# Loading y during the last attention steps, sharing W1 blocks between two token tiles, and a shorter router

## The edit

The first two tiles of y are loaded in steps 64 to 67 of attention, two quarter tiles a step, into the places of Wq and of x's transposed tiles; the W1 blocks move to the places that come free last. The first tile's y is combined ahead of the router's chain, the second's behind it. The order of units becomes a list `U1`: tiles 0 and 1 take blocks 0 to 7 in turn, then each its blocks 8 to 15; tiles 6 and 7 are interleaved over ten blocks. The router works on 128 partitions, with one reduction by a matmul of ones and no detour over ScalarE and GpSimd. At most two gathers of W1 are in flight, not four. The first group of the second stage reads W2 blocks as they land, before all are combined.

```diff
-    wraw = bvw(0, 128, 32768)
-    wblk = wraw.rearrange("p (j x) -> p j x", x=2048)
+    wblk = [bvw(28672 + 4096 * j if j < 7 else 86016 + 4096 * (j - 7), 128, 2048)
+            for j in range(16)]
-    buf = [114688, 143360]
+    buf = [57344, 0]
...
+    U1 = [(k, j) for j in range(8) for k in (0, 1)]
+    U1 += [(k, j) for k in (0, 1) for j in range(8, 16)]
+    U1 += [(k, j) for k in range(2, 6) for j in range(16)]
+    U1 += [(6, j) for j in range(6)]
+    for j in range(10):
+        U1 += [(7, j), (6, j + 6)]
+    U1 += [(7, j) for j in range(10, 16)]
+    POS = {kj: u for u, kj in enumerate(U1)}
...
+        def ldy(k, r):
+            if k >= 2:
+                sp.wait_ge(s_p[3], POS[k - 2, 15] + 1)
+            sp.dma_start_transpose(
+                out=yraw[k % 2][:, :, r * 256:(r + 1) * 256],
+                in_=y_scr[k * TOKP + r * 256:k * TOKP + (r + 1) * 256, :]
+            ).then_inc(s_ldy[k % 2], 16)
...
+            if T == 2 * NG + NH:
+                sp.wait_ge(s_c[0][3], 2 * NG + NH)
+                for b in range(2):
+                    sp.wait_ge(s_yst[b], 16 * 4)
+            if 0 <= T - 2 * NG - NH < 4:
+                for r in range(2):
+                    ldy((T - 2 * NG - NH) // 2, 2 * (T % 2) + r)
...
-        sp.wait_ge(s_pj, 4 * NH)
-        ldy(0)
-        ldy(1)
...
+        for step in range(4):
+            y_combine(0, step)
+        prod = dsc[:, 0:64].rearrange("p (e c) -> p e c", c=8)
+        dve.wait_ge(s_rpe, 1)
+        c = mark(dve.tensor_copy(dsc[:, 64:72], PF[:, 0:8]))
+        for e in range(8):
+            i_r = dve.tensor_tensor(prod[:, e, :], wrc[:, e * 8:e * 8 + 8], dsc[:, 64:72],
+                                    ALU.mult)
+        dve.reduce_sum(dsc[:, 72:80], prod, axis=AXX).then_inc(s_rdve, 1)
+        dve.wait_ge(s_rpe, 2)
...
+        for step in range(4):
+            y_combine(1, step)
...
                 h_relu(q, 0, 0, s_h11)
-                if q + 1 < 16:
-                    w1_combine(q + 1)
+                for j in range(1, 16):
+                    if q == POS[0, j] - 1:
+                        w1_combine(j)
...
+                for j in range(16):
+                    if q == POS[NTP - 1, j] + 4:
+                        w2_combine(j)
...
-        pe.matmul(PF[0:8, 0:512], ones8[:, :], ysum[:, 0:512], start=True, stop=True)
-        pe.matmul(PF[0:8, 512:1024], ones8[:, :], ysum[:, 512:1024],
-                  start=True, stop=True).then_inc(s_rpe, 1)
+        for c in range(8):
+            i_r = pe.matmul(PF[:, c:c + 1], ysum[:, c * 128:(c + 1) * 128], onesf[:, 0:1],
+                            start=(c == 0), stop=True, skip_group_check=True)
+        i_r.then_inc(s_rpe, 1)
...
-                    pe.wait_ge(s_w2comb, 16)
+                    pe.wait_ge(s_ldh1[0], 16)
+                    group2w(bX[0], True, h4[:, :, 0, 0:128], slice(0, 512), s_q[1], 0, 15,
+                            landed=True)
+                    group2w(bZ[0], True, h4[:, :, 1, 0:128], slice(1024, 1536), s_q[2], 0, 15)
...
         for j in range(1, 16):
-            if j >= 4:
-                pool.wait_ge(s_gw1[j % 4], 16 * (j // 4))
+            if j == 1:
+                pool.wait_ge(s_gw1[0], 16)
+            else:
+                pool.wait_ge(s_gw1[(j - 2) % 4], 16 * ((j - 2) // 4 + 1))
             gather_w(w1_d, j, s_gw1[j % 4])
...
-            pool.wait_ge(s_p[3], NU1 - 15 + j)
+            pool.wait_ge(s_p[3], POS[NTP - 1, j] + 1)
             gather_w(w2_d, j, s_gw2[j % 4])
```

More of the change, by code:

```diff
@@ L48, in build_program @@
     wkf_d = nc.dram_tensor("wkf", [128, 2 * FD], F32, kind="ExternalInput")
-    wrt_d = nc.dram_tensor("wrt", [NEXP, D], F32, kind="ExternalInput")
-    br_d = nc.dram_tensor("br", [1, NEXP], F32, kind="ExternalInput")
+    wrc_d = nc.dram_tensor("wrc", [128, 64], F32, kind="ExternalInput")
+    br_d = nc.dram_tensor("br", [128, NEXP], F32, kind="ExternalInput")
     w1_d = nc.dram_tensor("w1", [NEXP * NPAIR * 128, 2048], F32, kind="ExternalInput")
@@ L75, in build_program @@
     wkf = sb("wkf_s", [128, 2 * FD], BF16)
-    eyef = sb("eyef_s", [128, 128], F32)
     bqc = sb("bqc", [128, 8], F32)
     bkc = sb("bkc", [128, 8], F32)
-    ones_row = sb("ones_row", [1, 128], BF16)
     iotap = sb("iotap_s", [128, 1], F32)
-    rowc = sb("rowc_s", [1, 16], F32)
-    dsc = sb("dsc", [128, 64], F32)
+    rowc = sb("rowc_s", [128, NEXP], F32)
+    brep = sb("brep_s", [128, NEXP], F32)
+    dsc = sb("dsc", [128, 112], F32)
     b1sel = sb("b1sel", [128, 32], F32)
@@ L140, in build_program @@
     ysum = fv(180480, 128, D)
-    wr8_sb = fv(184576, 8, D)
     bvrep = fv(188800, 128, H * 65)
-    prod8 = fv(188800, 8, 1040)
+    onesf = fv(188800, 128, 128)
+    wrc = fv(189312, 128, 64)
     cfix = fv(192960, 128, 260)
     bprep = fv(194000, 128, D)
-    wraw = bvw(0, 128, 32768)
-    wblk = wraw.rearrange("p (j x) -> p j x", x=2048)
-    w1b = wraw.rearrange("p (j dc f) -> p j dc f", dc=8, f=256)
-    wcb = [bvw(65536 + 16384 * i, 128, 8192) for i in range(3)]
+    wblk = [bvw(28672 + 4096 * j if j < 7 else 86016 + 4096 * (j - 7), 128, 2048)
+            for j in range(16)]
+    w1b = [w.rearrange("p (dc f) -> p dc f", f=256) for w in wblk]
+    wcb = [bvw(122880 + 16384 * i, 128, 8192) for i in range(3)]
     w1s2, w1s3, w1s4 = [w.rearrange("p (j dc f) -> p j dc f", dc=4, f=128) for w in wcb]
     w2t2, w2t3, w2t4 = [w.rearrange("p (j c) -> p j c", c=512) for w in wcb]
-    buf = [114688, 143360]
+    buf = [57344, 0]
     yraw = [bvw(o, 128, 8192).rearrange("p (dc t) -> p dc t", t=TOKP) for o in buf]
@@ L310, in sp_prog @@
         ldxA(2)
-        sp.dma_start(out=eyef[:], in_=eyef_d[:, :]).then_inc(s_const, 16)
+        sp.dma_start(out=brep[:], in_=br_d[:, :]).then_inc(s_const, 16)
         sp.dma_start(out=iotap[:], in_=iota_d[:, :]).then_inc(s_const, 16)
-        sp.dma_start(out=rowc[0:1, :], in_=rowc_d[:, :]).then_inc(s_const, 16)
+        sp.dma_start(out=rowc[:], in_=rowc_d[:, :]).then_inc(s_const, 16)
         sp.dma_start(out=bqc[:], in_=bq_d.rearrange("(c p) -> p c", p=128),
@@ L379, in sp_prog @@
                 sp.wait_ge(s_ctxf, 8)
-                sp.dma_start(out=wr8_sb, in_=wrt_d[:, :]).then_inc(s_wr, 16)
-                sp.dma_start(out=dsc[0:1, 40:48], in_=br_d[:, :]).then_inc(s_wr, 16)
+                sp.dma_start(out=wrc, in_=wrc_d[:, :]).then_inc(s_wr, 16)
             if 0 <= T - 37 < NH:
                 y_store(T - 37)
+            if T == 2 * NG + NH:
[5 more added lines that the diff above has]
+                    ldy((T - 2 * NG - NH) // 2, 2 * (T % 2) + r)
             if 0 <= T - 36 < NH:
                 x1_store(T - 36)
[L387 to L394, removed]
         for b in range(2):
@@ L398, in sp_prog @@
             sp.wait_ge(s_x1st[b], 16 * (NH // 2))
-        sp.wait_ge(s_pj, 4 * NH)
-        ldy(0)
-        ldy(1)
         def hstored(g):
-            last = 16 * (g // 4) + 15
+            last = POS[g // 4, 15]
             for r in range(3):
@@ L409, in ldh0 @@
             if g == 0:
-                sp.wait_ge(s_p[3], 16 * (NTP - 1))
+                sp.wait_ge(s_p[3], POS[NTP - 2, 15] + 1)
             elif g == 1:
@@ L436, in sp_prog @@
         for u in range(NU1):
[L437 to L440, removed]
+            k, j = U1[u]
+            for kn in range(2, NTP):
+                if u in (POS[kn - 2, 15], POS[kn - 2, 15] + 1):
+                    for r in range(2):
+                        ldy(kn, 2 * (u - POS[kn - 2, 15]) + r)
+            if u == POS[NTP - 2, 15] + 1:
                 ldh0(0)
@@ L551, in act_prog @@
             if q < NU1:
-                f0 = 2 * (q % 16)
+                f0 = 2 * U1[q][1]
                 act.wait_ge(s_p[1], q + 1)
@@ L559, in act_prog @@
                 u = q - 1
-                f1 = 2 * (u % 16) + 1
+                f1 = 2 * U1[u][1] + 1
                 act.wait_ge(s_p[4], u + 1)
@@ L847, in dve_prog @@
[L847 to L894, removed]
@@ L912, in y_combine @@
             i_c.then_inc(s_ycomb, 1)
+        for step in range(4):
+            y_combine(0, step)
+        prod = dsc[:, 0:64].rearrange("p (e c) -> p e c", c=8)
+        dve.wait_ge(s_wr, 16)
+        dve.wait_ge(s_rpe, 1)
+        c = mark(dve.tensor_copy(dsc[:, 64:72], PF[:, 0:8]))
+        dve.wait_ge(s_d, c)
+        for e in range(8):
+            i_r = dve.tensor_tensor(prod[:, e, :], wrc[:, e * 8:e * 8 + 8], dsc[:, 64:72],
+                                    ALU.mult)
+        c = mark(i_r)
@@ new lines, in dve_prog @@
+        dve.wait_ge(s_d, c)
+        dve.reduce_sum(dsc[:, 72:80], prod, axis=AXX).then_inc(s_rdve, 1)
+        dve.wait_ge(s_rpe, 2)
+        c = mark(dve.scalar_tensor_tensor(dsc[:, 80:88], PC[0][:, 0:8], 1.0 / SEQ, brep[:, :],
+                                          ALU.mult, ALU.add))
+        dve.wait_ge(s_d, c)
+        c = mark(dve.reduce_max(dsc[:, 104:105], dsc[:, 80:88], axis=AXX))
+        dve.wait_ge(s_d, c)
```

(139 more changed lines are left out.)

29 lines of the change are left out of this document (4 added, 25 removed).

## What the kernel has to compute

```python
x1 = x + attn(layernorm(x))              # 16 heads, 256 exp features each
y  = layernorm(x1)
scores = y.mean(over tokens) @ Wr + br   # 8 experts
e  = argmax(scores)
h  = relu(y @ W1[e] + b1[e])             # 1024 -> 4096
out = x1 + h @ W2[e] + b2[e]             # 4096 -> 1024
```

## The kernel as it stood

| | us |
|---|---|
| time, median of three runs | 3075.02 (3073.74 to 3080.13) |
| time of the profiled execution | 3074.6 |
| its span, slowest core (all: 3032.2 to 3073.0) | 3073.0 |
| TensorE busy | 2733.5 (89%) |
| TensorE busy in 1400 to 1420 / 1420 to 1440 / 1440 to 1460 | 0.32 / 6.22 / 18.07 |
| in 1460 to 1500 / 1500 to 1520 | 0 / 11.46 |
| in 1600 to 2200 | 597.07 |
| in 2220 to 2240 / 2240 to 2260 / 2260 to 2280 / 2280 to 2300 | 18.56 / 12.07 / 12.61 / 9.52 |
| granted TensorE clock in 1480 to 1500 / 2240 to 2260 | 0.50 / 0.74 |
| first gather of W1 issued | 1405.6 |

### Its profile

The page is one execution under the profiler, slowest core; times in us unless marked ns, Lnnn a source line. Parts: engine busy times, 40 slices in busy tenths (PEclk is TensorE's granted clock), DMA queues, the critical chain, the costliest instruction groups (busy, mean ns, idle before and its releaser), DMA issues.

```text
span 3073.0 us, 54223 instructions; the slowest of 8 cores (3032.2 to 3073.0 us)
## 1 busy us (share of the span) xinstructions
PE 2733.5 (89%) x17982; PEld 1520.4 (49%) x18310; DVE 1532.7 (50%) x3099; ACT 1141.6 (37%) x1542; POOL 548.7 (18%) x300
## 2 busy tenths in 40 slices
PE   1899999978888888873399999999969999999999
PEld 1566666656666666641144444444424444444444
DVE  3656565545565555553265544555644333333333
ACT  1566666655555555551144444444410000000000
POOL 1111111003444443442000000000121211112211
PEclk9999999999999999996699999999989999999999
DMA  9655555355767667659633444334774544555443
GB/s 185 166 131 131 131 134 143 104 108 151 199 186 197 182 182 195 171 160 129 117 100 101 117 114 114 102 105 110 152 177 165 178 165 164 177 185 177 173 165 123
DMA packets 346000, 458.49 MB, mean 149 GB/s; under 512 B 209772, under 2 KB 275708, under 8 KB 333444
## 3 DMA queue, kind: packets, MB, share of 16 engines
q1 hardware_dynamic: 327284, 395.47, 47.0%
q0 software_dynamic: 9232, 25.97, 5.2%
q10 hardware_dynamic: 9216, 33.56, 2.7%
HBM read 249.69 MB, written 180.36 MB: 140 GB/s over the span
## 4 chain that ended last, share of the span: by engine, by line
PE 77%; DVE 6%; issue 5%; ACT 5%; SPq 4%; DMA 2%; DVEq 0%; ACTq 0%; POOL 0%; POOLq 0%
PE pc L1257 21%; PE pc L1219 20%; PE pc L1158 9%; PE pc L1150 5%; PE pc L1176 5%; ACT arena L487 4%; PE pa L1257 3%; PE pa L1219 3%; PE pf L1046 3%; SPq L391 3%; PE pf L1088 3%; DMA hscr<-arena 2%; PE pa L1108 1%; PE pa L1067 1%; DVE bnst L609 1%
## 5 line engine op out<-in xcount | busy, mean ns | idle before, releaser
L1219 PE MATMUL pc<-arena 128*128 128x512 bf16 x3010 | 684.6, 381 | 94.3 <-DVE arena L893 50.8
L1257 PE MATMUL pc<-arena 128*128 128x512 bf16 x3010 | 668.3, 381 | 21.2 <-DVE arena L937 12.6
L487 ACT ACTIVATE arena<-pf 128x1024 bf16<-128x1024 f32 x512 | 523.7, 1023 | 362.3 <-PE pf L1088 197.6
L1219 PEld LDWEIGHTS pc<-arena 128*128 128x128 bf16 x3072 | 300.5, 98 | 457.3 <-issue 98.0
L1158 PE MATMUL pc<-arena 128*128 128x256 bf16 x3584 | 436.8, 274 | 65.9 <-DVE arena L639 65.0
L1257 PEld LDWEIGHTS pc<-arena 128*128 128x128 bf16 x3072 | 300.8, 98 | 383.8 <-issue 23.5
L1158 PEld LDWEIGHTS pc<-arena 128*128 128x128 bf16 x3584 | 351.8, 98 | 137.3 <-issue 69.4
L998 DVE SCALAR_TENSOR_TENSOR arena<-pc,arena 128x512 f32<-128x512 f32 x192 | 132.8, 691 | 433.4 <-PE pc L1257 420.3
L917 DVE SCALAR_TENSOR_TENSOR arena<-pc,arena 128x512 bf16<-128x512 f32 x256 | 176.8, 691 | 275.2 <-ACT arena L576 157.5
L1382 POOL TENSOR_TENSOR arena<-arena,ctxT 128x1024 f32<-128x1024 f32 x64 | 150.8, 2376 | 611.3 <-DMA arena<-x1scr 611.3
L1176 PE MATMUL pc<-arena 128*128 128x512 bf16 x934 | 231.0, 379 | 6.0 <-DMA arena<-arena 1.3
(11 more groups left out here) (110 smaller groups left out, 2577.3 us busy)
## 6 DMA issues: line engine op xcount, KB each, us to landing
arena<-x SPq DMA_DIRECT2D x64, 1024.0 KB, 7.3
hscr<-arena SPq DMA_DIRECT2D x128, 512.0 KB, 2.9
arena<-hscr SPq DMA_DIRECT2D x64, 1024.0 KB, 5.6
x1scr<-arena SPq DMA_DIRECT2D x32, 1024.0 KB, 4.3
arena<-x1scr SPq DMA_DIRECT2D x32, 1024.0 KB, 9.3
out<-arena ACTq DMA_DIRECT2D x64, 512.0 KB, 4.4
xqscr<-arena SPq DMA_DIRECT2D x16, 1792.0 KB, 8.8
arena<-xqscr SPq DMA_DIRECT2D x16, 1792.0 KB, 11.3
```

Source lines behind the costliest of these rows:

```text
L487: act.activation(qk[f % 4], PF[:, :], AF.Exp).then_inc(s_exp, 1)
L1219: i_m = pe.matmul(bank, wt[:, dc, :], mv[:, dc, :], start=(first and dc == 0), stop=(dc == 3), skip_group_check=True)
L1257: i_m = pe.matmul(bank, wt[:, i, :], mv[:, i, :], start=(first and i == 0), stop=(i == 15), skip_group_check=True)
```

## A guess before measuring

TensorE was taken to bound both feed-forward stages, with the change touching only its standstills at the two stage boundaries. From 3075 us, 63 us at the first and 17 us at the second came off: 2995 us, between 2974 and 3020.

## Measured

Run time went down by 2.5%.

The changed kernel takes 2999.32 us (median of four runs, 2998.12 to 3001.49). Its time is 0.975 of the time before, with a 95% interval of 0.9736 to 0.9764, so about 76 us went. Executions in which the cores of a die ran slower at a lower granted clock are left out of every time here; of the last experiment one execution is left, and from its profile only cores and stretches at the usual clock are read.

A forecast was written before the change was run, and what follows sets the result against it.

The forecast's parts named there:

- That contention, not the loads themselves, made them long: First boundary: y's eight loads hold SyncE's queue 93.35 us beside W1 gathers; elsewhere one load issues in a median 2.8 us.
- That attention would not be held up: End of attention: all eight loads are issued from about 1331 to 1390, before any gather, without delaying the last projections.
- The first unit was forecast near 1412: First boundary: first gather lands by 1408 or 1409, its block is combined in 2 us, TensorE starts near 1412.
- The router was forecast 4 us shorter: Before the first W1 gather: the router gives its index some 4 us sooner, at about 1401.
- the combining of y's first tile, which was to fit under the last sums: Attention's end: combining y was to fit under the last sums; no separate size given.
- The sum for the first boundary, 63 us: Attention to steady feed-forward work: start as if at 1416 against 1484, 68 us, less 5 us, leaving 63 us.
- the 5 us that the prediction took off: First boundary: deduction from 68 us for attention transposes and gathers slowed by the loads, 5 us.
- The argument that shared blocks matter since a gather is asked for only every 12 us: First units: tiles sharing W1 blocks ask for a gather only every 12 us; no separate gain given.
- 17 us for the second boundary: Between feed-forward stages: spread gathers and a first group running ahead of the combining return about 17 us.
- The wait for the last combined W2 block, 12.6 us: Second boundary: TensorE waits 12.6 us for this block; counted among the waits from which about 17 us should return.
- The waits in the last units (about 9 us): Second boundary: TensorE waits 9.2 us for a late store of h; spread gathers were to help.
- The other side: Loads hold up the last projections and the gather chain starves TensorE: 68 us lost and some 10 more, 3085; slower 0.02.

The follow-up runs named there:

- the last experiment: Early loads of y with their places and the new router only, everything else as in the kernel before the change: 3023.3 us, one execution.

## Review

### Why the prediction was right, and where it missed

The main cause: before, the eight transposing loads of y's first two tiles ran beside the gathers of W1. That held SyncE's queue for 93 us and kept the stores of h behind the loads until 1486 us, where the first store then took 18.8 us to land, so on the slowest core TensorE stood still for 50 us with its three staging buffers full; and the first gathered block landed after 7 to 20 us, by the core, and not after 6 to 7. Some 5 us of the gain are another thing: y's first tile is now combined before that block lands, and no longer behind it. Loaded during the last steps of attention, the loads hold the queue for 27 us. The time lost between attention and steady feed-forward work (the stretch's length less 6.045 us for each unit done in it) falls from 99.4 to 37.8 us (medians over cores), 62 of about 76 us. With the early loads, their places and the new router alone, the loss was 54.2 us; with late loads and all the rest it was 75.7.

- **That contention, not the loads themselves, made them long: right, and measured.** At their old place but with no gather until they had landed, they took 23.3 us, and the kernel 3020 us, against 36 to 59 us and 3041 to 3053 us with two gathers beside them. The forecast's 16.7 us for a gather was the median over W1 and W2; those of W1, the ones beside the loads, took 20.2 to 23.3 us. The Trainium skill, page "DMA: Bandwidth & Descriptors", section "Queues, rings and completion order", says that each DMA engine takes turns between the queues that have work, packet by packet. These runs agree in that SyncE's loads and stores slow down as gathers are added: 23 us for the loads with none, 36 to 59 with two, 71 to 102 with four (over the cores), and for a store of h a median of 2.9 us over the whole kernel before, 11 with two gathers and 18 with four. They don't show the order of packets.
- **That attention would not be held up: right.** Its last matmul ended at a median of 1380.7 us, against 1382.6. The first unit was forecast near 1412 and began at 1407.75. The router was forecast 4 us shorter and is 3.9 shorter from the last sum of y on (8.5 against 12.4). But the combining of y's first tile, which was to fit under the last sums, lengthened them: from attention's last matmul to the first gather it is 19.6 us with the change, 18.1 with that combining behind the router, and 21.9 before, so 2.3 us were won there.
- **The sum for the first boundary, 63 us: right in size (61.6), but one of its parts was not named.** After the start, two stores of h each took 11 us to land among the gathers and held TensorE for 5.3 us; the 5 us that the prediction took off were put to slower attention transposes and gathers, so that the size fits is in part luck. TensorE also began 4 us sooner than forecast. The limit to two gathers in flight, to which it gave no price, keeps this small: with four in flight those stores took 18.8 and 18.0 us. From the losses in single profiles, early loads and router bring 45 us (99.4 to 54.2), the limit some 11 (54.2 to 42.9, tiles in order in both), and shared W1 blocks 2.5 to 5 (42.9 to 37.8, 39.1 or 40.4 in three kernels with them). The split depends on the order in which the parts are put in: moving the loads back out of the whole change cost 38 us and not 45, and by another way, since with shared blocks the first unit needs both tiles of y. The argument that shared blocks matter since a gather is asked for only every 12 us was thus of little weight: in order, the kernel took 3005.0 us.
- **The step that failed: 17 us for the second boundary, of which 8.4 came** (medians: 8.8 less lost in the last units, 0.4 more behind them). The wait for the last combined W2 block, 12.6 us, was taken as time to be won. It stood beside another chain of nearly the same end: last store of h, load of x1, b2 added by GpSimd, first sums on VectorE. From the first stage's last matmul to the end of that chain it was 25.5 us before and 26.0 with the change. With the head start TensorE does its first two groups sooner and then waits 16.0 us for that chain; without the head start the last stage was as long (799.1 and 799.4 us against 799.4). Asking for x1 about 9 us sooner returned 2.4 us, as the load then took 12 us instead of 7, with other transfers beside it.
- **The reason given for the part that did come was also too narrow.** The waits in the last units (about 9 us) were put to crowded W2 gathers. With gathers one a unit again but the load of the first group of h moved to before the first of them, nothing was lost (-1.9 us). With that load back at eight units before the end, 11.7 us were lost. That load is two transfers of 1 MB falling among gathers and stores; spreading the gathers is one cure (the change has the load six units before the end), moving this load another. In that last run W2 was also combined one unit sooner, and this was not tried by itself.
- **The other side**, 3085 us if loads and gathers starved TensorE, did not occur: W1's gathers landed in a median of 7.9 us, against 22.5.

### What to carry to other kernels

When a queue's transfers take several times their usual time, look at what runs beside them, and move them to a stretch with free DMA time; if that can't be done, one kind after the other can beat both at once (3020 against 3046 us here). Limit how many large gathers are in flight when small staging buffers need stores to land. Before a wait is counted as gain, follow the other chain that ends near the same point: only the time until that one ends can be won.

### What the runs showed of the hardware

In the changed kernel two VectorE operations took 2.95 us each where the same ones took 1.23 us a few lines before, and the two sums of GpSimd beside them took 5.99 us in place of 4.39:

```profile
1384.93 1.23 DVE L854 TENSOR_TENSOR arena<-arena 128x2048 bf16<-128x2048 bf16 x1
1386.26 2.95 DVE L857 TENSOR_TENSOR arena<-arena 128x2048 bf16<-128x2048 bf16 x1
1389.32 2.95 DVE L860 TENSOR_TENSOR arena<-arena 128x2048 bf16<-128x2048 bf16 x1
```

They were placed there to fill idle time of VectorE, ahead of the router. The sum of y is on the path to the router, so this place costs 1.6 us of what it hides (5.99 less 4.39); with the combining behind the router, the first gather came 18.1 us after attention's last matmul and not 19.6. The Trainium skill, page "SBUF — State Buffer", section "SBUF: two separate sides", says that VectorE operations with two SBUF inputs and GpSimd operations that read SBUF lock each other out of a shared port pair for a whole instruction. The rows agree: both sides grew, and after the overlap the same four operations took 1.22 or 1.23 us each again (1398.9 to 1404.1).
